# A token list by two classes, its tile one-hots scaled by ScalarE, and a fold moved into attention

### What is the reference?

```python
x = x + 0.5 * ffn(layernorm(x))
x = x + attn(layernorm(x))
x = x + 0.5 * ffn(layernorm(x))

def ffn(x):                      # 16 experts of 128, top 2, one shared expert
    scores = sigmoid(x @ gate_w)
    selected = top_k(scores + expert_bias, 2)
    top = scores[selected] / (scores[selected].sum() + 1e-20)
    shared = silu(x @ shared_gate) * (x @ shared_up) @ shared_down
    return shared + sum_e comb[:, e] * (silu(x @ gate[e]) * (x @ up[e])) @ down[e]

def attn(x):                     # 3 heads of 256, softmax over the queries' axis
    w = softmax(Q @ K.T / 16, axis=2)
    return mean_heads(w @ V) @ fc_w.T + fc_b
```

### Which lines change?

The list has two classes, the first batch and the rest, in place of four; with that, 32 segments in place of 64, and three operations on one class each become one. Several of the list's small tiles move from SBUF to PSUM (`beyond`, `seg_first`, `seg_le`, `class_cum`, `next_back`). The tile one-hots are multiplied by token numbers by ScalarE, a token tile at a time. TensorE's second shared product is issued ahead of the packing of the expert numbers; ScalarE casts weights 8 to 10 ahead of the first SiLU. The last of the six folds leaves expert step 36 for attention unit 1. The first batch's gathers go every second step, to step 44 in place of 41, and what follows them moves by one step.

```diff
-    FOLD_STEPS = (8, 15, 22, 29, 32, 36)
-    FOLD_LOADS = {8: 1, 10: 2, 17: 3, 24: 4, 30: 5}
+    FOLD_STEPS = (8, 15, 22, 29, 32)
+    LAST_FOLD = HEADS * 2 - 1
+    FOLD_LOADS = {8: 1, 10: 2, 17: 3, 24: 4, 37: 5}
-    FIRST_GATHERS = {30: 0, 32: 1, 33: 2, 35: 3, 36: 4, 38: 5, 39: 6, 41: 7}
-    FIRST_COMBINES = {33: 0, 36: 1, 39: 2, 42: 3}
+    FIRST_GATHERS = {30: 0, 32: 1, 34: 2, 36: 3, 38: 4, 40: 5, 42: 6, 44: 7}
+    FIRST_COMBINES = {32: 0, 36: 1, 40: 2, 44: 3}
-    FIRST_VALUES_STEP = 49
+    FIRST_VALUES_STEP = 50
...
+        class_cum = consts[:, 240:272].rearrange("p (c e) -> p c e", e=E)
+        next_back, seg_first, seg_le = consts[:, 272:288], consts[:, 288:289 + SEGMENTS], consts[:, 336:336 + SEGMENTS]
...
             shared_gu(0, 0)
+            shared_gu(0, 1)
             pack_experts()
-            shared_gu(0, 1)
...
+                if u == 1:
+                    fold(LAST_FOLD)
                 if u > 0:
                     attn_values(u, b, h, m)
...
+            def scale_tokens(t0, t1):
+                act.wait_ge(s_picked, 1)
+                for t in range(t0, t1):
+                    flat = pick_tile[:, t].rearrange("p k n -> p (k n)")
+                    act.activation(flat, flat, ACT.Copy, scale=token_no[:, t:t + 1]).then_inc(s_token, 1)
...
-            shared_silu(0, 0)
             for n in LOADED[8:11]:
                 split_weight(n)
+            shared_silu(0, 0)
+            scale_tokens(0, NT)
             shared_silu(0, 1)
...
-                for c in range(1, B):
-                    chained(dve.tensor_tensor(where[:, c * TB:], where[:, c * TB:], parts[c - 1], ALU.subtract))
+                chained(dve.tensor_tensor(beyond, beyond, seg_step.unsqueeze(1).to_broadcast([P, NT - TB, E]), ALU.mult))
+                chained(dve.tensor_tensor(where[:, TB:], where[:, TB:], beyond, ALU.subtract))
...
-                chained(dve.tensor_scalar(seg_le[:], seg_first[:, 0:LISTED], tile_start, None, ALU.is_le))
-                chained(dve.tensor_tensor(seg_le[:], seg_le[:], expert_step, ALU.mult))
+                chained(dve.tensor_scalar(seg_le, seg_first[:, 0:SEGMENTS], tile_start, None, ALU.is_le))
+                chained(dve.tensor_tensor(seg_le, seg_le, expert_step, ALU.mult))
...
             pick_lanes(2)
-            scale_tokens()
             pick_lanes(3)
```

More of the change, by code:

```diff
@@ L65, in macaron @@
     Y_BUFS = PAIRS
-    FOLD_STEPS = (8, 15, 22, 29, 32, 36)
-    FOLD_LOADS = {8: 1, 10: 2, 17: 3, 24: 4, 30: 5}
-    FOLD_PLACE = (0, 1, 0, 1, 0, 1)
+    FOLD_STEPS = (8, 15, 22, 29, 32)
+    LAST_FOLD = HEADS * 2 - 1
+    FOLD_LOADS = {8: 1, 10: 2, 17: 3, 24: 4, 37: 5}
+    FOLD_PLACE = (0, 1, 0, 1, 0, 0)
     PIECE_STEPS = (3, 10, 17, 24)
@@ L71, in macaron @@
     FIRST_TILES = TB * TOPK + E - 1
-    FIRST_GATHERS = {30: 0, 32: 1, 33: 2, 35: 3, 36: 4, 38: 5, 39: 6, 41: 7}
-    FIRST_COMBINES = {33: 0, 36: 1, 39: 2, 42: 3}
[L74 to L78, removed]
-    FIRST_VALUES_STEP = 49
+    SEGMENTS = 2 * E
+    FIRST_GATHERS = {30: 0, 32: 1, 34: 2, 36: 3, 38: 4, 40: 5, 42: 6, 44: 7}
+    FIRST_COMBINES = {32: 0, 36: 1, 40: 2, 44: 3}
+    FIRST_SCALES = {37: 0, 44: 1}
+    FIRST_NORMS = {39: 0, 45: 1}
+    FIRST_TURNS = {40: 0, 46: 1}
+    FIRST_RSTD = 40
+    FIRST_G_STEPS = {48: 0, 49: 1}
+    FIRST_VALUES_STEP = 50
     NI = SLOT_TILES
@@ L165, in macaron @@
         with (nc.sbuf_tensor("pick_lane", [P, len(pairs_of), P], F16) as pick_lane,
[L166 to L173, removed]
+              nc.sbuf_tensor("pick_tile", [P, NT, TOPK, TILE_COLS], F16) as pick_tile):
             pass
@@ L271, in macaron @@
         logits_all = bank[SIDE_BANK][:, BANK - NT * E:]
-        RANKED = NT + B
+        RANKED = NT + 2
         rank = bank[FRONT_BANK][:, 0:RANKED * E].rearrange("p (t e) -> p t e", t=RANKED)
@@ L277, in macaron @@
         expert_at = top8_at[0:1].rearrange("p t k -> p (t k)").bitcast(I32)[:, 0:AT_LOADS * PER_LOAD]
-        expert_step = reach[:].rearrange("p k t e -> p (k t e)")[:, 0:LISTED]
+        expert_step = reach[:].rearrange("p k t e -> p (k t e)")[:, 0:SEGMENTS]
         tile_row = tile_at[:].bitcast(F16)[:, 0:TILE_COLS]
@@ L285, in macaron @@
         score, biased, where = tiles_by_expert(0), tiles_by_expert(1), tiles_by_expert(6)
+        beyond = bank[SIDE_BANK][:, 0:(NT - TB) * E].rearrange("p (t e) -> p t e", e=E)
         work = tiles_by_expert(4, TOPK)
@@ L291, in macaron @@
         tiles = [consts[:, 192:192 + TOPK * NT].rearrange("p (k t) -> p k t", k=TOPK)]
-        tile_les = [consts[:, 256:256 + E], tile_le[:]]
-        counted = [consts[:, 280:281], tile_expert]
+        class_cum = consts[:, 240:272].rearrange("p (c e) -> p c e", e=E)
+        next_back, seg_first, seg_le = consts[:, 272:288], consts[:, 288:289 + SEGMENTS], consts[:, 336:336 + SEGMENTS]
+        cum_before = lane[:].rearrange("p k t -> p (k t)")
+        class_start, seg_back, seg_step = (tile_at[:, 24:40], ends[:, 0:E], tile_le[:])
         second = tiles_by_expert(2)
@@ L373, in macaron @@
         s_slots, s_experts, s_indexed, s_weights = sem("s_slots"), sem("s_experts"), sem("s_indexed"), sem("s_weights")
-        s_lane, s_token = sem("s_lane"), sem("s_token")
+        s_lane, s_token, s_picked = sem("s_lane"), sem("s_token"), sem("s_picked")
         s_id, s_mark, s_o_last = sem("s_id"), sem("s_mark"), sem("s_o_last")
@@ L568, in rank_tokens @@
                 if late:
-                    pe.matmul(rank[:, NT:, :], ones[:], half_tile[:].unsqueeze(1).to_broadcast([P, B, E]), start=False,
+                    pe.matmul(rank[:, NT:, :], ones[:], half_tile[:].unsqueeze(1).to_broadcast([P, 2, E]), start=False,
                               stop=False, skip_group_check=True)
                 for t in range(t0, t1):
-                    end_at = RANKED - t // TB
+                    end_at = RANKED - (t >= TB)
                     m = pe.matmul(rank[:, t + 1:end_at, :], ones[:],
@@ L614, in index_tokens @@
                     pe.wait_ge(s_lane, c + 1)
-                    pe.wait_ge(s_token, 1)
+                    pe.wait_ge(s_token, (c + 1) * CHUNK // TOPK)
                     for n in range(c * CHUNK, (c + 1) * CHUNK):
@@ L658, in first_turn @@
                 if n == 0:
-                    pe.wait_ge(s_fold_lo, len(folds))
+                    pe.wait_ge(s_fold_lo, LAST_FOLD)
                 else:
@@ L775, in make_g @@
                     pe.wait_ge(s_attn_lo, b * TB)
-                pe.wait_ge(s_fold_lo, h + 1)
+                pe.wait_ge(s_fold_lo, len(folds))
                 if n == KH:
@@ L1205, in split_e @@
                     act.wait_ge(s_y, NI)
-                    act.wait_ge(s_fold, len(folds))
+                    act.wait_ge(s_fold, LAST_FOLD)
                     act.wait_ge(s_comb, TB * TOPK)
@@ L1232, in act_program @@
                     split_e(u)
+                if u == 1:
+                    fold_split(LAST_FOLD)
                 act.wait_ge(s_v, u + 1)
@@ L1538, in list_tiles @@
                 nonlocal routed
-                dve.wait_ge(s_xn_out, 16 * B)
-                dve.wait_ge(s_pair_t, FRONT_PAIRS)
-                dve.memset(class_cum[:, 0, :], ROUND).then_inc(s_route, 1)
+                dve.memset(cum_before[:, 0:E], ROUND).then_inc(s_route, 1)
                 dve.memset(seg_first[:, 0:1], 0.0).then_inc(s_route, 1)
@@ L1545, in list_tiles @@
                 dve.wait_ge(s_rank, 2)
[L1546 to L1551, removed]
+                dve.tensor_scalar(class_cum, rank[:, RANKED - 1:NT - 1:-1, :], (P + 1) / 2.0, ROUND,
+                                  ALU.max, ALU.add).then_inc(s_route, 1)
@@ L1552, in list_tiles @@
+                dve.tensor_scalar(cum_before[:, E:], rank[:, RANKED - 1, :], (P + 1) / 2.0, ROUND, ALU.max,
+                                  ALU.add).then_inc(s_route, 1)
                 routed += 2
                 dve.wait_ge(s_route, routed)
-                dve.tensor_tensor(seg_back[:], class_start[:],
-                                  seg_first[:, 0:LISTED].rearrange("p (c e) -> p c e", e=E), ALU.subtract).then_inc(s_route, 1)
-                routed += 1
-                at, parts = 0, []
@@ L1558, in list_tiles @@
-                for c in range(1, B):
[L1559 to L1564, removed]
+                dve.tensor_scalar(class_start, class_cum[:, 0], -ROUND, None, ALU.add).then_inc(s_route, 1)
@@ new lines, in list_tiles @@
+                dve.tensor_tensor_scan(seg_first[:, 1:], class_cum.rearrange("p c e -> p (c e)"), cum_before, 0.0, ALU.add,
+                                       ALU.subtract).then_inc(s_route, 1)
+                routed += 2
+                dve.wait_ge(s_route, routed - 1)
+                dve.wait_ge(s_score, 1)
+                dve.tensor_tensor(beyond, rank[:, TB:NT, :], class_start.unsqueeze(1).to_broadcast([P, NT - TB, E]),
+                                  ALU.is_ge).then_inc(s_route, 1)
@@ L1565, in list_tiles @@
+                routed += 1
```

(32 more changed lines are left out.)

### Where does the old version spend its time?

How to read it: one execution, slowest core, us unless ns; L and a number is a source line. 1 busy time by engine, 2 the same in 40 slices (tenths; PEclk the granted TensorE clock), 3 DMA queues, 4 the chain that set the end, 5 groups by cost and what they waited for, 6 DMA issues and landing times. The chain is left out here.

```text
span 508.0 us, 10176 instructions
## 1 busy us (share of the span) xinstructions
PE 440.3 (87%) x2963; PEld 391.9 (77%) x2963; DVE 346.7 (68%) x1075; ACT 266.5 (52%) x712; POOL 279.3 (55%) x322
## 2 busy tenths in 40 slices
PE   1675589999889899999999999999978879999981
PEld 1343479999778689988888888988867777899971
DVE  6579866556676665467646875676676688777778
ACT  4862546667467444544454444444534554577750
POOL 5274774445772654376443755838748157366660
PEclk9987799999999999999999999999998989999996
DMA  8762246455764210011100111103101457466967
GB/s 293 247 210 81 63 139 195 150 182 166 206 136 99 72 32 1 2 41 43 32 10 21 45 40 45 57 11 121 52 23 67 145 179 249 134 188 193 305 221 254
DMA packets 44468, 60.33 MB, mean 119 GB/s; under 512 B 6080, under 2 KB 36800, under 8 KB 44416
## 3 DMA queue, kind: packets, MB, share of 16 engines
q1 hardware_dynamic: 34688, 37.11, 23.0%
q0 software_dynamic: 7584, 20.98, 14.0%
q10 hardware_dynamic: 2144, 1.60, 1.0%
HBM read 34.75 MB, written 24.91 MB: 117 GB/s over the span
## 5 line engine op out<-in xcount | busy, mean ns | idle before, releaser
L2186 POOL TENSOR_TENSOR e_sp<-raw,e_sp 128x512 fp32r<-128x512 f32 x48 | 62.3, 1297 | 64.5 <-ACT e_sp L1208 63.9
L434 PE MATMUL bank<-v_sp,e_sp 128*128 128x256 f32 x576 | 77.8, 285 | 2.4 <-DVE x_sb L1772 2.0
L434 PEld LDWEIGHTS bank<-v_sp,e_sp 128*128 128x128 f32 x576 | 74.9, 192 | 6.4 <-issue 2.8
L434 PE MATMUL bank<-g_sp,xT 128*128 128x512 f32 x288 | 75.8, 399 | 0.0
L2146 POOL DMA_INDIRECT raw<-xn_dram,gather_at x47 | 46.6, 992 | 31.7 <-PE bank L440 23.3
L1229 ACT ACTIVATE raw<-bank,softmax_row 128x512 f32<-128x512 f32 x48 | 33.2, 691 | 54.4 <-DVE softmax_row L1937 54.0
L2111 POOL DMA_INDIRECT pair_dram<-raw,slot_i x47 | 46.0, 978 | 26.9 <-ACT raw L1095 23.6
L434 PEld LDWEIGHTS bank<-g_sp,xT 128*128 128x128 f32 x288 | 52.2, 191 | 9.6 <-DVE g_sp L1758 0.3
L434 PE MATMUL bank<-w_hi,e_sp 128*128 x188 | 51.6, 297 | 1.1 <-DVE e_sp L1741 0.7
L1741 DVE TENSOR_TENSOR e_sp<-bank,e_sp 128x128 fp32r<-128x128 f32 x94 | 27.2, 289 | 35.1 <-ACT e_sp L1065 34.8
L1937 DVE TENSOR_REDUCE softmax_row<-bank 128x1 f32<-128x512 f32 x48 | 32.9, 686 | 25.0 <-PE bank L434 24.5
(11 more groups left out here) (308 smaller groups left out, 1104.0 us busy)
## 6 DMA issues: line engine op xcount, KB each, us to landing
stage<-slab_dram SPq DMA_DIRECT2D x47, 136.0 KB
y_dram<-stage SPq DMA_DIRECT2D x47, 128.0 KB, 2.6
late_pair<-pair_dram SPq DMA_DIRECT2D x16, 256.0 KB, 4.5
slab_dram<-stage SPq DMA_DIRECT2D x17, 136.0 KB
stage<-in_w_pack SPq DMA_DIRECT2D x6, 384.0 KB, 5.2
stage_more<-in_w_pack SPq DMA_DIRECT2D x6, 384.0 KB, 3.3
x_sb<-in_x SPq DMA_DIRECT2D x4, 512.0 KB, 7.0
xn_dram<-xn_all SPq DMA_DIRECT2D x4, 512.0 KB, 5.0
```

The lines of the kernel that those rows point to most:

```text
L434: m = pe.matmul(dst, lhs[k][l], rhs[k][r], start=(first and k == 0 and i == 0), stop=(last and k == n - 1 and i == 2), skip_group_check=True)
L2186: pool.tensor_tensor(e_sp[:, i, 1, :], e32[:, i, :], e_sp[:, i, 0, :].bitcast(F32), ALU.subtract).then_inc(s_e_lo, 1)
```

### How fast was the old version?

| | |
|---|---|
| median of 3 runs | 507.49 us (506.5 to 507.61) |
| profiled execution, its span | 509.23 us, 508.0 us |
| busy: TensorE, VectorE, ScalarE, GpSimd | 87%, 68%, 52%, 55% |
| TensorE busy, tenths, first 8 of 40 slices | 1 6 7 5 5 8 9 9 |
| ScalarE, cast of a 128x128 tile, mean | 0.27 us |
| ScalarE, SiLU of a 128x512 tile (L1003) | 0.60 us |

### Faster or slower?

Faster: a run takes 1.1% less time than it did.

The changed kernel takes 501.35 us (median of 4 runs, 500.96 to 501.75) against 507.0 us of the kernel before on the same chip: a ratio of 0.9888, 95% interval 0.9871 to 0.9905, or 5.7 us (4.8 to 6.5) less. The forecast was 502.2, in a range of 500.2 to 504.6.

What follows compares the result with a forecast made beforehand. The prediction took VectorE's chain and ScalarE's late second SiLU to delay the first expert stage. 6.1 us off VectorE's chain should bring the first gather 5 us earlier, plus 0.3 from later moves: 502.2 us, range 500.2 to 504.6.

Steps and rivals of the forecast that it cites:

- The main cause: Between router and first expert stage: GpSimd's first gather moves from 56.91 to near 52 us, 5 us earlier.
- VectorE's chain: VectorE's listing of tokens and picking of tiles and lanes before the first gather: 6.1 us shorter.
- fewer list operations: VectorE's token list: two of three subtracts (0.95 us) go, the same in two other triples, about 1.5 us.
- GpSimd's last split: Weight split before the first gather, behind ScalarE's pieces, second SiLU and cast: expected to end near 51.5 us.
- The count in PSUM: Two 64-column VectorE operations of 1.62 and 1.75 us, seemingly waiting for GpSimd's weight splits: about 2.9 us less together.
- The token multiply: Leaves VectorE for ScalarE ahead of the first gather: 1.74 us off VectorE's chain.
- The pieces: ScalarE's 16 pieces of the token multiply, at 0.27 us each like its 128x128 cast: about 4.3 us, beside the lane picks.
- The rival: ScalarE's pieces cost 0.60 us each, 16 end near 53, split about 58; time near 510 us; chance of slower 0.05.
- The later moves: Last fold into attention, gathers spread: about 0.4 us lost, perhaps 0.5 to 1 won, 0.3 us in the sum.
- the moved fold: Last fold's 1.89 us enter an attention unit where TensorE idles 1.48 us for VectorE: about 0.4 us lost there.

### Why was the prediction right in its sum and wrong in some of its terms?

**The main cause, as forecast in place and size.** The change makes GpSimd's first gather, and with it the whole first expert stage, start earlier. From the start of VectorE's token list to the first gather it takes 15.50 us in place of 20.37, 4.87 less; the forecast had 5. With the later moves undone and only the front changed, this stretch was 15.51 and the kernel stood at 0.9899 of before (5.1 of the 5.7 us; interval 3.4 to 6.8). With the later moves alone the stretch was 20.34 and the kernel at 0.9988.

**Where the 4.87 us come from.** The forecast took 6.1 us off VectorE's chain: 1.5 for fewer list operations, 2.9 for the count, 1.74 for the token multiply. The row indices do come 5.81 earlier behind the list's start (13.47 in place of 19.28), and 6.27 in the kernel with the later moves undone (13.01), whose front is the same. The list proper is 1.54 shorter by the two traces (3.81 to 2.27). The first gather gained less than that, 4.87, as the forecast had it too, because GpSimd's last split, behind ScalarE, then is the limit. But two of the terms were named too simply, and one was missing.

- *The count in PSUM* was said to be worth about 2.9. Those two operations do shrink by 2.85, but with that alone in the kernel before, the first gather gained 1.84 and the time 1.8 us: the tile pick met GpSimd's split next and took 2.73 in place of 1.75. VectorE's multiplies and the pick, with both inputs in SBUF, and GpSimd's weight splits wait for each other, and the one that waits is shown as long. The Trainium skill, "SBUF — State Buffer", section "Who interferes with whom", says that a VectorE instruction with two SBUF inputs contends with a GpSimd instruction that reads SBUF, and that the order of issue decides which of them blocks. The trace agrees: 2.73 for the pick that starts under a split, and 3.35 for the split behind it, 1.81 when free.
- *The early casts* had no term in the sum at all. Casting weights 8 to 10 ahead of the first SiLU lets GpSimd finish its splits at 40.88 us, 0.08 before the tile pick starts. With these casts put back the pick took 2.64 and the first gather came 0.89 us later: a gain of 3.98 in place of 4.87. So that the forecast's 5 came out was in part luck: it counted the count's 2.9 in full, and only the casts, on which it had put nothing, kept the pick from giving part of it back. But the same early casts in the kernel before, with the count in PSUM, brought the time to 1.0001 of before: the splits then met the four-class list, three of whose operations, with all operands read from SBUF, took 3.7 us in place of 0.7. So the list in PSUM and the early casts gain together; with the list still in SBUF the early casts gave back what the count in PSUM had gained.
- *The token multiply* was counted as 1.74 us off VectorE, with the remark that ScalarE's pieces then stand ahead of GpSimd's last split. That remark turned out to take most of the 1.74 back. With the multiply back on VectorE the first gather came 0.32 us later, and the kernel stood at 0.9894 against 0.9888, which the times can't tell apart. The pieces cost 4.35 us (4.3 forecast). That this fits is luck in part: the forecast took the 0.27 us of a single cast of 128x128; a piece takes 0.36, and only because pieces overlap does one start 0.27 behind the other. ScalarE became the limit: its last piece ends at 47.1, the split at 50.67 (51.5 forecast), the indices were there at 49.7. So moving the multiply to ScalarE, which the change's title names, is worth about 0.3 us of 4.9 by the traces.

**The rival.** The forecast's way to a slower kernel, pieces at 0.60 us each, did not come about: they started 0.27 apart. Its price was also too high. In the changed kernel the gather starts 4.46 us behind the end of the last piece (47.09 to 51.55); pieces that end at 53 would by this estimate have put it near 57.5, 0.5 us later than the 56.91 of before, and the time near 508 and not near 510.

**The later moves: the sign right, one term wrong.** The forecast had 0.4 us lost in attention for the moved fold and 0.5 to 1 won in the expert stage. In attention nothing was lost: from the first to the fourth unit's split it takes 11.51 us before and 11.48 after; the forecast set the fold's 1.89 against the 1.48 that TensorE waited in one unit, but the 0.80 of the next unit's wait is gone as well. In the expert stage the traces show 0.8 to 1.45 won. By the times the later moves alone gave 0.6 us, between 1.4 gained and 0.2 lost, so the forecast's net of 0.3 is low by the traces and not refuted by the times.

Together: 4.9 in the front, and behind it 0.8 to 1.45 by the traces or 0.6 by the times, against a measured 5.7 (4.8 to 6.5). The split of the front among list, count and order is read from traces and single edits that interact, so it is no exact sum. The two classes without the PSUM tiles, and TensorE's shared product ahead of the packing, were not tried by themselves, so what each of them is worth stays open.

### What carries over to other kernels?

An operation that takes several times what its neighbours of the same size take can be a wait in disguise: look for the other engine's instruction that ends when it does. In this kernel 1.62 and 1.75 us for 64 columns were such waits, and 0.29 and 0.23 the work. Taking those operations out of the way moved the wait to the next one of its kind, from the count to the tile pick and, with other casts, to the list; it left the path to the first gather only when no such pair overlapped there, by place (an operand in PSUM) and by time (the splits earlier) together. Work handed from one engine to an idle one is worth only what the idle engine's own successors don't need of that time: here 0.3 us of 1.74.

### What did the runs show of the hardware?

I had expected VectorE to wait for GpSimd's weight splits, and not the reverse: GpSimd's split of 1.8 us took 3.04 when VectorE's token multiply of 1.74 had begun 0.37 to 0.38 us ahead of it, in all five kernels that multiply on VectorE alike (3.04 or 3.05), and 1.82 when that multiply stood on ScalarE.

Not every VectorE operation on SBUF waits. Those with two SBUF inputs did (the tile pick, 2.73 in place of 1.75; a scan, 1.05 in place of 0.30), and so did some with one SBUF input and the result in SBUF: a tensor_scalar of 64 columns (1.77 in place of 0.18) and, in the changed kernel, the cast of the slot numbers behind the indices (1.07 in place of 0.16), which ends with GpSimd's last split and is not on the way to the first gather. A reduction from SBUF (0.69) and a tensor_scalar from SBUF to PSUM (0.20) under the splits took no longer than elsewhere.

A small operation can also slip in between two splits: the count's comparison took 1.62 us in the profile of the kernel before and 0.25 in that of the kernel with only the later moves, whose front is the same, while the stretch to the first gather was the same to 0.03 us. What one operation saved, a later one waited.
